# Matmuls on a tile of ones in TensorE's gaps and ahead of every scores matmul

**Trace summary.** One profiled execution on the slowest core, in us unless ns is written; L12 is line 12 of the kernel. 1 busy time (PEld: TensorE's weight loads), 2 busy tenths in 40 slices (PEclk: granted clock), 3 DMA queues, 4 the chain that ended last, 5 costly groups with the idle time before them and its releaser, 6 DMA issues.

```text
span 156.5 us, 2627 instructions; the slowest of 8 cores (154.6 to 156.5 us)
## 1 busy us (share of the span) xinstructions
PE 133.7 (85%) x461; PEld 91.3 (58%) x461; DVE 132.3 (85%) x821; ACT 114.9 (73%) x412; POOL 78.9 (50%) x180
## 2 busy tenths in 40 slices
PE   0399999988877899979999999998999999896550
PEld 0276757563563559657875767764563785675330
DVE  0547399989999999999989999999999999991452
ACT  5078674235969999497565846789898779999982
POOL 7853393968757788344630422232445924533500
PEclk9999999999999655555555555555555555559975
DMA  3980000000000000000000000000000000000011
GB/s 46 216 243 5 0 4 0 0 0 0 2 0 0 4 0 0 4 0 4 0 0 2 0 0 0 0 4 0 0 4 2 2 0 0 2 0 0 2 37 34
DMA packets 3067, 2.42 MB, mean 15 GB/s; under 512 B 229, under 2 KB 2794, under 8 KB 3050
## 3 DMA queue, kind: packets, MB, share of 16 engines
q1 hardware_dynamic: 3050, 2.25, 5.7%
HBM read 1.99 MB, written 0.26 MB: 14 GB/s over the span
## 4 chain that ended last, share of the span: by engine, by line
PE 51%; ACT 20%; issue 10%; POOL 10%; DVE 5%; DMA 2%; SPq 0%; ACTq 0%; POOLq 0%; DVEq 0%
PE ps_scores L1379 16%; PE ps_ctx L1379 9%; PE ps_probsT L1595 6%; PE ps_b L1379 6%; PE ps_d L1379 5%; POOL pr L725 4%; ACT ex L1234 3%; ACT exr L1244 3%; DMA vec<-in_early 2%; PE ps_e L1379 2%; ACT top_exps L1213 2%; PE ps_a L1379 2%; ACT sc_sb L977 2%; PE ps_c L1379 2%; ACT prT L977 1%
## 5 line engine op out<-in xcount | busy, mean ns | idle before, releaser
L795 DVE MATCH_REPLACE8 rest<-top,rest 128x128 f32<-128x128 f32 x192 | 51.0, 270 | 0.0
L780 DVE MAX8 top<-rest 128x8 f32<-128x128 f32 x192 | 45.2, 274 | 0.0
L1379 PE MATMUL ps_scores<-kmaskT,qT 32*128 32x256 f32 x62 | 36.7, 691 | 3.5 <-ACT sc_sb L977 2.9
L725 POOL TENSOR_TENSOR pr<-ex,exr 128x256 f32<-128x256 f32 x31 | 22.3, 728 | 18.3 <-ACT exr L1244 18.3
L1379 PEld LDWEIGHTS ps_ctx<-vaug,prT 128*128 128x128 f32 x96 | 22.2, 329 | 4.0 <-issue 1.9
L1595 PE MATMUL ps_probsT<-ident_sb,pr 128*128 128x128 f32 x63 | 20.0, 417 | 4.5 <-ACT prT L977 2.0
L1379 PEld LDWEIGHTS ps_scores<-kmaskT,qT 32*128 32x128 f32 x62 | 15.0, 299 | 13.2 <-ACT sc_sb L977 6.9
L1379 PE MATMUL ps_ctx<-vaug,prT 128*128 128x9 f32 x96 | 21.7, 352 | 0.0
L1595 PEld LDWEIGHTS ps_probsT<-ident_sb,pr 128*128 128x128 f32 x63 | 10.4, 213 | 13.9 <-issue 7.3
L1234 ACT ACTIVATE ex<-sc_sb,negmax 128x128 f32<-128x128 f32 x50 | 16.8, 398 | 1.0 <-POOL pr L725 1.0
L977 ACT ACTIVATE sc_sb<-ps_scores 128x256 f32<-128x256 f32 x31 | 11.9, 384 | 7.1 <-PE ps_scores L1379 7.0
(11 more groups left out here) (307 smaller groups left out, 248.0 us busy)
## 6 DMA issues: line engine op xcount, KB each, us to landing
w_sb<-in_w SPq DMA_DIRECT2D x2, 256.0 KB
wts<-in_weights SPq DMA_DIRECT2D x2, 192.0 KB, 4.6
win_sb<-in_in_proj_w SPq DMA_DIRECT2D x1, 256.0 KB, 4.8
cst<-in_late SPq DMA_DIRECT2D x1, 204.0 KB, 5.0
x_sb<-in_x SPq DMA_DIRECT2D x1, 192.0 KB, 6.5
ctx_sb<-in_ctx SPq DMA_DIRECT2D x1, 192.0 KB, 6.6
out<-out_sb SPq DMA_DIRECT2D x1, 128.0 KB, 3.6
out<-out_sb SPq DMA_DIRECT2D x2, 64.0 KB, 1.6
```

Source lines behind the costliest of these rows:

```text
L725: g_.tensor_tensor(pr[:, u % RING, :, :], ex[:, u % RING, :, :], exr[:, u % RING, :, :], ALU.subtract)\
L780: ins = v.max(top[:, s, j, 8 * r:8 * r + 8], left(j))
L795: ins = v.match_replace(rest[:, s, j, :], top[:, s, j, 8 * r:8 * r + 8], left(j), TAKEN)
L1379: return t.matmul(out_, lhsT, rhs, start=start, stop=stop)
```

**Timings so far.**

| what | value |
|---|---|
| median of 3 runs | 158.22 us |
| the profiled execution, its own time | 158.21 us |
| its span, slowest core (core 1) | 156.5 us |
| spans of the 8 cores | 154.6 to 156.5 us |
| TensorE busy with matmuls | 133.7 us, 85%, 461 matmuls |
| VectorE busy | 132.3 us, 85% |
| ScalarE busy | 114.9 us, 73% |
| GpSimd busy | 78.9 us, 50% |
| share of the chain that ended last, TensorE | 51% |
| the same, ScalarE / GpSimd / VectorE | 20% / 10% / 5% |
| mean granted TensorE clock of the 8 cores | 0.613 to 0.699 |

**Reference program.**

```python
x = layernorm(x + mixer(x, ...))       # RMS norm, causal conv, SiLU, projections, chunked scan, gate
x = layernorm(x + xattn(x, ctx, ...))
x = layernorm(x + ffn(x, ...))         # 128 -> 512 -> 128, quantised

def xattn(queries, keys, values, ...):           # 16 heads of 8 channels
    scores = einsum('bhqe,bhke->bhqk', Q, K) / sqrt(8)
    top_vals, top_idx = top_k(scores, 32)        # of 128 keys
    A = softmax(scores with all others at -inf)
    return einsum('bhqk,bhke->bhqe', A, V) @ Wo + bo
```

**Change tried.** A tile of 128 x 128 ones in bfloat16 is added, set by GpSimd as the first of its steps. `busy` is a matmul with that tile as weights and its columns, read twice, as the 256 moving columns; its 128 x 256 result lands in a PSUM bank and is overwritten later. Ten new steps `warm.0` to `warm.9` stand in ORDER before and between the steps of the front and issue 31 such matmuls into `ps_d`; `warm.0` waits for the tile. Each of the 31 `scores` steps (the first unit has a path of its own) issues 9 more into `ps_scores`, after its waits and before its own matmul. The rest of ORDER is as it was.

```diff
+WARM = (6, 1, 3, 4, 3, 1, 7, 2, 3, 1,)
+FILL = 9
...
-    setup_idents.0 squares.0 rms.0 x_turn.0 xs.0 setup_keys.0 xs_turn.0 setup.0 xn.0 conv.0 ctx_turn.0
-    project_kv.0 conv_exp.0 ctxT_copy.0 conv_cap.0 conv_sigmoid.0 wqc.0 silu.0 project_dt.0 wqc_copy.0
...
+    setup_idents.0 squares.0 rms.0 warm.0 x_turn.0 xs.0 setup_keys.0 warm.1 xs_turn.0 setup.0 xn.0 conv.0 warm.2
+    ctx_turn.0 warm.3 project_kv.0 conv_exp.0 ctxT_copy.0 conv_cap.0 conv_sigmoid.0 wqc.0 silu.0 warm.4 project_dt.0
...
+    rope_sum.0 project_gate.0 xT_copy.0 kw_copy.0 cap_cum.0 vin.0 warm.5 mixer_residual.0 decay.0 chunk_cum.0 warm.6
+    mk.0 decays.0 chunk_decay.0 rms.1 state.0 chunk_exps.0 bias.0 gate_exp.0 mk_copy.0 seed.0 gate_cap.0 squares.2
+    carry_cum.0 carry.0 warm.7 raw_start.0 xs.1 gate_sigmoid.0 bias_copy.0 mix.0 gated.0 k_copy_high.0 warm.8
...
+    warm.9 project_kv.1 first_scores.0 mixer_offset.0 quantise_w1.0 x1.0 top.0 x1_turn.0 project_v.0 x1T_copy.0
...
-        ident16 = sb("ident16", [P, P], BF16)
+        ident16, ones16 = sb("ident16", [P, P], BF16), sb("ones16", [P, P], BF16)
...
             def masks():
+
+                st.done(g_.memset(ones16[:, :], 1.0))
...
+            def busy(bank_):
+
+                mm(bank_[:, 0:HG * S].rearrange("p (j s) -> p j s", j=HG), ones16[:, :],
+                   ones16[:, :].unsqueeze(1).broadcast_to([P, HG, S]))
+
+            def keep_busy(n):
+
+                if n == 0:
+                    t.wait_ge(q["pool_steps"], 1)
+                for _ in range(WARM[n]):
+                    busy(ps_d)
...
                     t.wait_ge(q["scores_copied"], u - 1)
+                for _ in range(FILL):
+                    busy(ps_scores)
                 mm(ps_scores[:, 0:HG * S], qT[rows, token(b)],
```

More of the change, by code:

```diff
@@ L101 @@
 ORDER = [(step, int(n)) for step, n in (each.split(".") for each in """
-    setup_idents.0 squares.0 rms.0 x_turn.0 xs.0 setup_keys.0 xs_turn.0 setup.0 xn.0 conv.0 ctx_turn.0
-    project_kv.0 conv_exp.0 ctxT_copy.0 conv_cap.0 conv_sigmoid.0 wqc.0 silu.0 project_dt.0 wqc_copy.0
-    setup_mix.0 k_copy_low.0 project_values.0 dt_exp.0 dt_cap.0 kw.0 rope.0 softplus.0 cum.0 squares.1
-    rope_sum.0 project_gate.0 xT_copy.0 kw_copy.0 cap_cum.0 vin.0 mixer_residual.0 decay.0 chunk_cum.0 mk.0
-    decays.0 chunk_decay.0 rms.1 state.0 chunk_exps.0 bias.0 gate_exp.0 mk_copy.0 seed.0 gate_cap.0 squares.2
@@ L107 @@
[L107 to L110, removed]
-    conv_exp.1 top.4 top.5 scores.2 top.6 clip_xn.2 scores_copy.2 conv_cap.1 top.7 conv.2 conv_sigmoid.1 top.8
@@ new lines @@
+    ctx_turn.0 warm.3 project_kv.0 conv_exp.0 ctxT_copy.0 conv_cap.0 conv_sigmoid.0 wqc.0 silu.0 warm.4 project_dt.0
+    wqc_copy.0 setup_mix.0 k_copy_low.0 project_values.0 dt_exp.0 dt_cap.0 kw.0 rope.0 softplus.0 cum.0 squares.1
+    rope_sum.0 project_gate.0 xT_copy.0 kw_copy.0 cap_cum.0 vin.0 warm.5 mixer_residual.0 decay.0 chunk_cum.0 warm.6
+    mk.0 decays.0 chunk_decay.0 rms.1 state.0 chunk_exps.0 bias.0 gate_exp.0 mk_copy.0 seed.0 gate_cap.0 squares.2
+    carry_cum.0 carry.0 warm.7 raw_start.0 xs.1 gate_sigmoid.0 bias_copy.0 mix.0 gated.0 k_copy_high.0 warm.8
@@ new lines @@
+    xs_turn.1 ctx_turn.1 rms.2 project_out.0 ctxT_copy.1 xn.1 xs.2 first_raw.0 mixer_sum.0 clip_xn.1 mixer_rstd.0
+    warm.9 project_kv.1 first_scores.0 mixer_offset.0 quantise_w1.0 x1.0 top.0 x1_turn.0 project_v.0 x1T_copy.0
+    top.1 k_copy_high.1 project_q.0 xs_turn.2 top.2 q_copy.0 scores.1 xn.2 k_copy_low.1 top.3 conv.1 scores_copy.1
+    conv_exp.1 top.4 top.5 scores.2 top.6 clip_xn.2 scores_copy.2 conv_cap.1 top.7 conv.2 conv_sigmoid.1 top.8
+    v_attn_copy.0 v_attn_copy.1 silu.1 conv_exp.2 quantise_w2.0 top.9 top.10 top.11 scores.3 scores_copy.3 top.12
@@ new lines @@
+    scores.4 top.13 ctx_turn.2 scores_copy.4 project_dt.1 dt_exp.1 top.14 project_values.1 conv_cap.2 top.15
+    scores.5 v_copy.1 dt_cap.1 project_gate.1 top.16 rope.1 softplus.1 ctxT_copy.2 gate_exp.1 cum.1 scores_copy.5
+    conv_sigmoid.2 top.17 mixer_residual.1 cap_cum.1 scores.6 chunk_cum.1 decay.1 top.18 vin.1 decays.1 neg_max.0
+    scores_copy.6 top.19 chunk_decay.1 exps.0 scores.7 exps_rest.0 state.1 neg_max.1 top.20 chunk_exps.1
+    project_kv.2 exps.1 seed.1 neg_max.2 gate_cap.1 exps.2 carry_cum.1 top.21 carry.1 exps_rest.1 mix.1 top.22
@@ new lines @@
+    gate_sigmoid.1 residual.0 silu.2 project_out.1 top.23 mx_copy.1 k_copy_low.2 gated.1 neg_max.3 top.24 neg_max.4
+    scores_copy.7 neg_max.5 project_dt.2 mixer_sum.1 top.25 mixer_mean.1 project_values.2 mixer_spread.1 top.26
+    mixer_rstd.1 mixer_offset.1 top.27 neg_max.6 x1.1 probs.0 exps_rest.2 x1_turn.1 top.28 probs.1 x1T_copy.1
+    dt_exp.2 probs.2 project_q.1 exps.3 top.29 probs_turn.0 q_copy.1 dt_cap.2 scores.8 v_copy.2 top.30 softplus.2
+    rope.2 probsT_copy.0 top.31 project_gate.2 scores_copy.8 k_copy_high.2 top.32 scores.9 v_attn_copy.2 cum.2
@@ new lines @@
+    times_v.0 top.33 cap_cum.2 probs_turn.1 scores_copy.9 top.34 probsT_copy.1 neg_max.7 exps_rest.3 decay.2
+    scores.10 exps.4 chunk_cum.2 vin.2 top.35 probs_turn.2 decays.2 fold.0 chunk_decay.2 top.36 probsT_copy.2
+    exps_rest.4 neg_max.8 top.37 scores_copy.10 residual.1 chunk_exps.2 exps.5 probs.3 scores.11 state.2 exps_rest.5
+    neg_max.9 seed.2 probs_turn.3 top.38 gate_exp.2 scores_copy.11 probs.4 times_v.1 exps.6 carry_cum.2 top.39
+    probs.5 exps.7 times_v.2 carry.2 exps.8 top.40 mixer_residual.2 probsT_copy.3 exps_rest.6 top.41 neg_max.10
@@ new lines @@
+    times_v.3 exps_rest.7 top.42 fold_copy.0 probs_turn.4 mix.2 top.43 scores.12 mx_copy.2 top.44 probsT_copy.4
+    exps.9 fold.1 neg_max.11 probs.6 top.45 gate_cap.2 exps.10 top.46 scores_copy.12 probs_turn.5 gate_sigmoid.2
+    scores.13 top.47 fold_copy.1 gated.2 top.48 probsT_copy.5 exps_rest.8 probs.7 probs_turn.6 scores_copy.13 top.49
+    project_out.2 exps_rest.9 probsT_copy.6 top.50 times_v.4 mixer_sum.2 top.51 scores.14 mixer_mean.2 probs.8
+    mixer_spread.2 probs_turn.7 top.52 probsT_copy.7 fold.2 mixer_rstd.2 top.53 exps.11 mixer_offset.2 neg_max.12
@@ new lines @@
+    top.54 probs.9 scores_copy.14 times_v.5 x1.2 probs.10 top.55 exps_rest.10 times_v.6 exps_rest.11 top.56
+    times_v.7 neg_max.13 neg_max.14 top.57 quantise_bias.0 x1_turn.2 probs_turn.8 x1T_copy.2 top.58 scores.15
+    ctx_copy.0 inverse.0 probsT_copy.8 top.59 project_q.2 scores_copy.15 times_v.8 top.60 q_copy.2 exps.12
+    neg_max.15 probs.11 probs_turn.9 top.61 probsT_copy.9 scores.16 exps.13 top.62 probs_turn.10 scores_copy.16
+    fold_copy.2 top.63 scores.17 probsT_copy.10 scores_copy.17 top.64 times_v.9 neg_max.16 scores_copy.18 top.65
@@ L141 @@
+    scores.18 top.66 probs_turn.11 turn_weights.0 exps.14 top.67 exps_rest.12 scores.19 exps_rest.13 top.68 fold.3
+    exps.15 neg_max.17 probs.12 top.69 scores_copy.19 probsT_copy.11 normalise.0 exps_rest.14 top.70 probs.13
     probs_turn.12 fold_copy.3 probs.14 scores.20 top.71 scores_copy.20 probs.15 times_v.10 top.72 probsT_copy.12
     probsT_copy.13 times_v.11 top.73 times_v.12 top.74 probs_turn.13 top.75 scores.21 exps_rest.15 top.76
-    probs_turn.14 scores_copy.21 times_v.13 exps.16 top.77 exps_rest.16 neg_max.18 probs.16 scores.22
@@ L144 @@
[L144 to L168, removed]
@@ L169 @@
-    probsT_copy.31 times_v.30 clip_hidden.1 probsT_copy.32 out_spread.0 times_v.31 out_rstd.0 times_v.32
-    hidden_bias.2 attn_sum.2 out_offset.0 attn_rstd.2 out.0 x2.2 clip_x2.2 relu.1 xq_turn.2 ffn_out.1 xqT_copy.2
-    hidden.2 out_sum.1 ffn_residual.2 out_mean.1 clip_hidden.2 out_spread.1 out_rstd.1 out_offset.1 ffn_out.2
-    out.1 out_sum.2 out_rstd.2 out.2
+    probs_turn.14 scores_copy.21 times_v.13 exps.16 top.77 exps_rest.16 neg_max.18 probs.16 scores.22 probsT_copy.14
+    top.78 copy_weights.0 probs_turn.15 neg_max.19 times_v.14 top.79 probsT_copy.15 scores_copy.22 times_v.15 top.80
@@ new lines @@
+    scores.23 top.81 ctx_copy.1 inverse.1 attn_residual.0 exps.17 top.82 normalise.1 exps_rest.17 probs.17 on_turn.0
+    top.83 probs_turn.16 oT_copy.0 scores_copy.23 top.84 neg_max.20 exps.18 attn_out.0 neg_max.21 exps.19 probs.18
+    top.85 scores.24 attn_sum.0 top.86 probsT_copy.16 exps.20 scores_copy.24 top.87 exps_rest.18 scores.25
+    exps_rest.19 top.88 exps_rest.20 times_v.16 attn_mean.0 top.89 scores_copy.25 attn_spread.0 probs_turn.17
+    scores.26 top.90 probsT_copy.17 attn_rstd.0 probs_turn.18 top.91 attn_offset.0 times_v.17 x2.0 top.92
@@ new lines @@
+    scores_copy.26 hidden_bias.0 clip_x2.0 exps.21 top.93 neg_max.22 x2_round.0 neg_max.23 probs.19 probsT_copy.18
+    top.94 xq_turn.0 exps.22 probs.20 probs_turn.19 exps.23 top.95 scores.27 xqT_copy.0 probsT_copy.19 top.96
+    times_v.18 scores_copy.27 exps_rest.21 neg_max.24 probs.21 top.97 hidden.0 exps_rest.22 exps_rest.23
+    probs_turn.20 top.98 probs.22 scores.28 probsT_copy.20 h_round.0 top.99 ffn_residual.0 top.100 scores_copy.28
```

(20 more changed lines are left out.)

**Forecast.** The prediction took VectorE's searches to bind from 19.5 us to about 140 us. Front 2.5 us, VectorE's waits 1.3 us and tail 0.4 us sum to 4.2 us: 158.2 - 4.2 = 154.0 us, range 150.0 to 160.0.

**Outcome.** The kernel became slower: 174.09 us, median of 4 runs (171.96 to 174.86), against 158.20 us (157.84 to 158.25). The profiled execution took 174.86 us; its slowest core, core 7, spans 173.2 us. Among the 8 cores of that one execution the spans run from 159.3 to 173.2 us; before they differed by 1.9 us.

What follows compares the result with a forecast made beforehand.

Steps and rivals of the forecast that it cites:

- TensorE was at the lower level before, the front included: Whole kernel before the change: TensorE runs at its lower clock almost throughout; scores pair 1.22 us at 22 us, 0.69 at 50.
- I expect the clock to rise early in the front and mostly stay up.: TensorE from the front onward: dense bfloat16 columns raise the clock; real work per unit then halves to roughly 1.5 us.
- At the lower level a unit needs 1.9 us of fillers and 3 us of own work, of VectorE's 3.8 us.: TensorE per unit, if the clock is low: 1.9 + 3 us exceed 3.8 us, starving VectorE by over 1 us.
- The strongest way to the other side: Units: clock falls between bursts or never rises; about 170 us with a third, 195 with all; chance of slower 0.26.
- The front gives 2.5 us.: Front, before VectorE's searches: halving TensorE's busy time frees almost 5 us, other engines and 31 fillers leave 2.5 us.
- VectorE's waits shrink by 1.3 us: VectorE's searches: of about 2 us of waits, including 0.72 us before one search, 1.3 us go.
- the tail gives 0.4 us: Tail of the kernel: already mostly at the higher clock, so it gives only 0.4 us.

**Why the prediction was wrong.**

The prediction was 154.0 us with a range of 150 to 160; measured were 174.1 us. A filler is one of the added matmuls on the tile of ones: 31 stand in the front, nine ahead of the scores of each of the units 1 to 31. Point by point:

- **TensorE was at the lower level before, the front included, though the granted clock reads 1.00 there.** Right. The pair of scores matmuls took 1.22 us at 22 us and 0.69 us at 50 us. In the changed kernel the same pair takes 0.69 us already at 21.6 us. The Trainium skill, "TensorE: Matmul & The Clock Gate", section "What's actually happening", has the half rate as the default state that activity releases. The trace agrees about the start; that activity releases it did not hold later on, where TensorE was busy 43.9 of 44 us on one core and the clock stayed at 0.51.
- **"I expect the clock to rise early in the front and mostly stay up."** This step failed. The clock rose, but on the slowest core it was low for 3.4 us at 42.5 us, fell again near 73 us, stayed low until about 118 us and was low once more from 135 to 155 us. On that core 4.0 us without fillers lay before the fall (68.7 to 72.7 us), with a pair of scores matmuls, transposes, 32-row and 9-column matmuls. Once low, TensorE busy in every slice, nine fillers per unit included, did not bring it back for 44 us, while another core of the same execution was back after 7 us with the same instructions. The mean granted clock of the cores lay between 0.76 and 0.89, and the spans roughly follow it: in one other execution the core with 0.783 took 171.8 us and the core with 0.887 155.8 us. In that same section the Trainium skill warns that the moment of the change varies from run to run of one kernel; here it varies from core to core of one execution, and the metric takes the slowest.
- **At the lower level a unit needs 1.9 us of fillers and 3 us of own work, of VectorE's 3.8 us.** The fillers were sized right (2.05 us from the first of nine to the scores at the lower level, 1.1 us at the higher one). The 3 us of own work had no row behind them and were too few for the kernel as a whole: before, TensorE was busy 82.3 of 86 us at the lower level, about 3.6 us per unit. Units differ; in units 15 to 22 of the changed kernel own work and fillers together took 4.8 us per unit, about the 4.9 of the prediction. So at the lower level fillers have almost no room, and only scores made ahead hide them: with the scores' fillers alone, one core went through 17 us at 0.50 without a hole in VectorE, because its scores were 9 us ahead. With four fillers per unit instead of nine, 0.99 us each time, the clock stayed at 0.50 for 100 us and the kernel took 180.5 us.
- **The strongest way to the other side: the clock falls between bursts, VectorE starves, about 170 us with a third of the units.** This is what happened: of units 1 to 31, nine (15 to 23) and the last three ran low on the slowest core, and the kernel took 174 us. From units 15 to 22 each unit took 1.1 us more than VectorE's 3.6 us, as forecast. The mechanism was named and priced, and given too small a chance.
- **The front gives 2.5 us.** It gave 0.3 us in the mean and lost 2.5 us on the latest core. The first search started at 17.5 to 22.0 us on the 8 cores, mean 19.1, before at 19.3 to 19.6. Cores whose clock rose late paid for the fillers at the lower rate. With the front's fillers alone the kernel took 159.8 us, 0.7% more than before.
- **VectorE's waits shrink by 1.3 us and the tail gives 0.4 us.** The waits for scores grew from 1.9 to 17.0 us. The tail, what follows the last search, grew by 2.7 us. Its last stretch ran at the lower level (0.50 between 160 and 173 us), which explains about 1.5 us of it by the cores that were low there before; the rest is open.

The main cause of the measured outcome: in stretches at the lower TensorE clock the nine fillers ahead of each scores matmul take 2.05 us of an engine that had about 0.2 us per unit to spare, and VectorE, which sets the time, waits for scores once those made ahead are used up. These waits grew by 15.1 us on the slowest core, whose span grew by 16.7 us, and 16.0 of their 17.0 us fell in its two long low stretches. Without these fillers the kernel took 159.8 us; with them alone, 177.5 us; with them moved ahead of the probability transposes, 177.8 us. That for these nine the clock decides, and not their count or place alone, is shown by the core that stayed high longest in one execution (155.8 us, where the slowest took 171.8 us), and by four fillers being dearer than nine. With sixteen the count costs too: the kernel took 183.0 us at a mean clock near 0.93. Not settled is what exactly lets the clock fall at about 73 us, and why one core recovers and the other does not; no run isolated that.

And the possible gain was small from the start. Even the cores that kept a mean clock of 0.88 or more took 155.8 to 159.9 us, where all cores took 154.6 to 156.5 us before, because VectorE's searches need 120 us between the first and the last at either clock: 119.9 us before on most cores at a clock near 0.64, and 119.9 us on a core at 0.888 when only the scores' fillers were in. A little was there to gain: with the front's fillers and nine per unit in units 1 to 14 alone, single cores took as little as 151.5 us, but the slowest core still made it 165.1 us.

**What to carry to other kernels.**

Work that is added to raise TensorE's clock takes twice as long while the clock is low (2.05 us instead of 1.1 here), and it must fit at the low rate, or a fall that outlasts the results made ahead turns TensorE into the bottleneck. Ask first whether TensorE's rate is what ends the kernel: where VectorE is full from end to end, a faster TensorE buys a few waits. On many cores, judge by the spread of clocks and spans of all cores, since a gain that some get by luck of timing and others do not is a loss for the slowest.

**What the runs showed of the hardware that was not expected.**

- The granted clock of the 8 cores of one execution, with the same instructions, went apart at 80 us: 0.50 from 74 to 117 us on one, 1.00 from 80 to 110 us on another.
- A busy TensorE did not raise the clock: 43.9 us busy of 44, 174 matmuls with nine dense bfloat16 ones per unit among them, stayed at a clock of 0.51 on one core.
- The clock and the time did not move together: with 0, 4, 9 and 16 fillers ahead of the scores the cores' mean clocks were 0.61 to 0.64, 0.61 to 0.67, 0.76 to 0.87 and 0.89 to 0.95, and the times 159.8, 180.5, 174.1 and 183.0 us.
- The granted clock of a profile reads 1.00 ahead of its first recorded change, and the engine can be at the lower level there: before the change the pair of scores matmuls took 1.22 us at 22 us, at a reading of 1.00, and 0.69 us at 50 us.
